# Norm of the first block inside attention, first expert tiles inside the last shared block, expert tiles in turns of two

## The chip, the core and the metric

One program runs on one core of a Trainium2 chip. The metric is the device time in microseconds of one execution. The kernel before took 1435.45 us (median of three runs, 1433.26 to 1438.29).

## What is computed

A one-layer language model tower in float32: an embedding with a LoRA term, causal attention with 16 heads, and a mixture of experts with a shared feed-forward part, each of the last two behind a layer norm and with a residual. 64 sequences of 128 tokens, width 256.

```python
h = W[x] + 2.0 * (A[x] @ B)                          # 50257 x 256 table, rank 16
h = h + attn(layernorm(h))                           # 16 heads of 16, causal, softmax
z = layernorm(h)
shared = (silu(z @ sg.T) * (z @ su.T)) @ sd.T        # 512 hidden
scores = sigmoid(z @ router_w.T); sb = scores + bias # 16 experts in 4 groups of 4
# 2 of 4 groups by the sum of their best two, then 4 of the 8 experts left; weights from scores, normalised
hidden = silu(z @ gate_w[e]) * (z @ up_w[e])         # 64 hidden per expert
routed = sum over chosen e of w[e] * (hidden @ down_w[e])
h = h + shared + routed
```

## The kernel before, in words

All matrix products are made with three float32r matmuls (high by high, high by low, low by high), so each operand is split into a high half on ScalarE and a low half on VectorE (names `high_...` and `low_...`). Each engine has its own list of instructions, written out by hand as Python loops; engines wait for each other with counting semaphores, and each engine runs its list strictly in order. There is no scheduler: the order of the calls is the order on the engine.

**Attention block.** 32 pairs of sequences; `body(i)` on each engine handles pair i. In the last pair (sequences 62 and 63) the calls for a following pair are left out. On VectorE it ends with the mask step of sequence 63, then normalising and splitting the attention of 62 (`norm_attention(a)`, `split_attention(a)`), the copy of the turned odd probabilities of 63 (`copy_turned(b, 1)`), the addition of 62, the reciprocal of 63 and so on to the addition of 63. On TensorE `project_out(62)` waits for the split, and the transposes of sequence 63's later probabilities stand behind it.

**Expert block, shared part.** It is a block of its own behind attention: all engines pass from one to the other when attention is done. 16 groups of four sequences (512 tokens); `block_of(g)` on each engine. A group's norm has a VectorE part (`measure`, `average`, `spread`: statistics, mean and variance), a GpSimd part (`root`) and a ScalarE part (`norm`, four activations into `rows`). From block 0 on the norm of the next group and the statistics of the one after lie inside the running block; groups 0 and 1 are measured ahead of the loop. TensorE turns the rows (`turn_x`), computes four gate and four up pieces, the logits, and the down products one piece behind. VectorE ranks and chooses the experts of each token, and places each token in two expert groups' regions of a table of rows in DRAM (`expert_rows`); GpSimd scatters the rows there, in eight indirect DMAs per group (`scatter`), plus pad rows (`scatter_pad`). Blocks 0 to 11 make part 0 of the regions, blocks 12 to 15 part 1. `tile_table` on VectorE computes where each 128-row tile of a part starts and which weights' column it takes; part 0's table is made in block 12, part 1's in the tile loop.

**Expert tiles.** 140 tiles of 128 rows (102 of part 0, 38 of part 1). SyncE loads a tile's rows into one of `XS` = 8 buffers `xs`. Per tile t, TensorE turns the rows (`turn_tile`, two transposes into one of two banks), makes gate and up for the four experts of a group at once (`gate_and_up`, six matmuls of 512 columns, at a column read from the table), turns the middle (`turn_mid`) and makes the result (`result`, six matmuls of 256 columns). ScalarE copies the turned tile (`high_tile`), makes the silu (`gated_tile`), the high half of the middle (`high_mid`) and copies the result to SBUF (`copy_result`); VectorE makes the products (`mid`, `weigh_mid`) and low halves (`low_tile`, `low_mid`). GpSimd adds the result to the output in DRAM with an indirect DMA that accumulates (`scatter_result`). The copy of result t waits until the scatter of result t-2 has landed (`result_in`), as they share a buffer. In the loop TensorE's order for tile t is gate and up of t, result of t-2, turn of t+2, turn of the middle of t-1:

```python
for t in range(ALL_TILES):
    gate_and_up(t, columns)
    if t == 0:
        sum_up(1)
        pe.wait_ge(table_step, TABLE_STEPS + 1)
        turn_tile(1)
    if t >= 2:
        result(t - 2, columns.pop(t - 2))
    if t + 2 < ALL_TILES:
        turn_tile(t + 2)
    if t >= 1:
        turn_mid(t - 1)
```

Ahead of it TensorE finishes block 15 with `down(15, 3)` and waits until the scores are out and VectorE has added block 15's last shared product; VectorE first places block 15's tokens (`weigh_and_place`), and GpSimd scatters that block's eight row sets ahead of the first result.

## Time and profile before

| | before |
|---|---|
| median of runs | 1435.45 us |
| the profiled execution | 1432.1 us |
| its span | 1430.3 us |
| mean granted TensorE clock | 0.986 |
| TensorE busy | 1354.5 us (95%) |
| VectorE busy | 1094.4 us (77%) |
| ScalarE busy | 945.9 us (66%) |
| GpSimd busy | 596.3 us (42%) |
| DMA, mean over the span | 58 GB/s |

Attention runs from the start of the span to about 680 us, the shared blocks to about 1033 us, the expert tiles to the end. The profile comes from one execution, so its times are read against 1432.1 us, not against the median. Engines: PE is TensorE's matmuls and PEld its weight loads, DVE is VectorE, ACT ScalarE, POOL GpSimd, SP SyncE.

### The profile page before, as it was taken

To read this page: it belongs to the slowest core of one execution; us is meant where nothing else is said; L and a number is where in the kernel's file an instruction comes from. 1 tells how busy PE (TensorE), PEld (TensorE's weight loads), DVE (VectorE), ACT (ScalarE), POOL (GpSimd) and SP (SyncE) were. 2 spreads that over 40 slices of the span, in tenths; PEclk is the share of its full clock that TensorE was granted. 3 is DMA by queue.
4 is the path that set the end of the run, shared out by engine and by line. 5 is a ranking of instruction groups with operands and counts; after the bars stand their busy time and mean duration, and the time that the engine had idled before them with its cause. 6 is when DMAs were issued, how large, how long until landed. Compare 5 with 4: busy or idle time off the path is not lost.

```text
span 1430.3 us, 37327 instructions
## 1 busy us (share of the span) xinstructions
PE 1354.5 (95%) x11076; PEld 1139.3 (80%) x11076; DVE 1094.4 (77%) x4760; ACT 945.9 (66%) x3316; POOL 596.3 (42%) x690
## 2 busy tenths in 40 slices
PE   4999999999999999998799999999889999999997
PEld 4888888888888888886688888878767887788786
DVE  4899999999999999997577777787655655566564
ACT  4898888889888889887455555545344454445453
POOL 4233223322333223320254544455466555565555
PEclk9999999999999999999799999999999999999999
DMA  1010001000010010000022222222346655566565
GB/s 58 23 26 25 15 26 26 26 14 26 26 26 18 22 26 26 22 22 2 9 91 87 72 87 83 72 78 92 119 97 103 104 99 99 100 103 100 97 101 76
DMA packets 66865, 83.11 MB, mean 58 GB/s; under 512 B 10192, under 2 KB 59760, under 8 KB 66544
## 3 DMA queue, kind: packets, MB, share of 16 engines
q0 software_dynamic: 32384, 47.29, 17.2%
q1 hardware_dynamic: 34288, 33.43, 8.1%
q8 instruction: 98, 1.61, 0.5%
q14 instruction: 95, 0.78, 0.2%
HBM read 33.94 MB, written 46.74 MB: 56 GB/s over the span
## 4 chain that ended last, share of the span: by engine, by line
PE 42%; DMA 4%; DVE 3%; issue 1%; ACT 1%; POOL 1%; POOLq 0%; ACTq 0%; DVEq 0%
PE gate_ps L1140 10%; PE out_ps L1164 6%; PE gate_ps L1080 6%; PE up_ps L1080 6%; PE out_ps L1092 6%; DMA out<-silu,xs 4%; PE misc_ps L1046 2%; PE up_ps L1153 2%; PE misc_ps L1039 1%; PE misc_ps L1126 1%; PE aux_ps L1126 1%; PE aux_ps L1062 1%; DVE xT L1417 0%; PE aux_ps L1053 0%; ACT silu L1546 0%
## 5 line engine op out<-in xcount | busy, mean ns | idle before, releaser
L661 ACT ACTIVATE probs<-probs,neg_max 128x128 f32<-128x128 f32 x1024 | 396.5, 391 | 24.0 <-DVE recip L484 17.1
L977 POOL DMA_INDIRECT out<-silu,xs x140 | 217.9, 1556 | 151.6 <-ACT silu L1546 143.5
L476 DVE CUSTOM_DVE_ANT_0 probs<-scores_ps,mask 128x128 f32<-128x128 f32 x1024 | 228.3, 281 | 11.9 <-issue 11.0
L1140 PE MATMUL gate_ps<-ffn_hi,xT 128*128 x560 | 211.5, 418 | 3.4 <-DVE xT L1417 3.4
L661 ACT ACTIVATION_READ_ACCUMULATOR probs<-probs,neg_max 128x1 f32 x1024 | 194.6, 190 | 0.0
L230 POOL TENSOR_TENSOR rstd<-var_eps,minus_half 128x2 f32<-128x2 f32 x32 | 23.2, 725 | 386.5 <-DVE var_eps L533 386.5
L346 PE MATMUL turn_ps<-ident,probs 128*128 128x128 f32 x1024 | 149.0, 278 | 6.5 <-ACT probs L661 3.8
L943 POOL DMA_INDIRECT expert_rows<-rows,slot_int x128 | 127.1, 993 | 39.5 <-issue 30.3
L1423 DVE TENSOR_TENSOR hid<-gate_ps,silu 128x256 f32<-128x256 f32 x140 | 59.3, 424 | 103.5 <-ACT silu L1536 103.4
L1536 ACT ACTIVATE silu<-gate_ps 128x256 f32<-128x256 f32 x140 | 53.8, 384 | 123.7 <-PE gate_ps L1140 123.6
L346 PEld LDWEIGHTS turn_ps<-ident,probs 128*128 128x128 f32 x1024 | 113.1, 141 | 27.0 <-issue 26.5
L335 PE MATMUL scores_ps<-kT,qT 32*128 32x256 f32 x1536 | 124.7, 294 | 7.1 <-issue 5.8
L335 PEld LDWEIGHTS scores_ps<-kT,qT 32*128 32x128 f32 x1536 | 99.7, 185 | 28.4 <-issue 23.3
L1140 PEld LDWEIGHTS gate_ps<-ffn_hi,xT 128*128 128x128 f32 x560 | 106.4, 190 | 18.3 <-issue 4.0
L1140 PE MATMUL gate_ps<-ffn_lo,xT 128*128 x280 | 113.1, 404 | 0.4 <-issue 0.4
L1546 ACT ACTIVATE silu<-out_ps 128x256 f32<-128x256 f32 x140 | 53.7, 384 | 83.3 <-PE out_ps L1164 63.6
L668 ACT ACTIVATE probs_T<-turn_ps 128x512 f32<-128x512 f32 x128 | 75.7, 592 | 37.8 <-PE turn_ps L346 33.0
L1164 PE MATMUL out_ps<-ffn_hi,hid_hi 128*128 x280 | 87.9, 314 | 12.2 <-DVE hid_lo L1435 11.9
L550 DVE COPY probs_T<-turn_ps 128x512 f32<-128x512 f32 x128 | 87.7, 685 | 10.0 <-PE turn_ps L346 10.0
L1164 PEld LDWEIGHTS out_ps<-ffn_hi,hid_hi 128*128 128x128 f32 x280 | 52.6, 188 | 47.3 <-issue 47.0
L1504 ACT ACTIVATE hid_hi<-hid 128x512 fp32r<-128x512 f32 x64 | 40.3, 630 | 72.0 <-DVE hid L1331 72.0
L1080 PE MATMUL gate_ps<-xT,ffn_hi 128*128 128x512 f32 x256 | 83.9, 409 | 0.3 <-DVE xT L1223 0.3
(196 smaller groups left out, 3604.2 us busy)
## 6 DMA issues: line engine op xcount, KB each, us to landing
xs<-expert_rows SPq DMA_DIRECT2D x140, 132.0 KB, 2.6
out<-h SPq DMA_DIRECT2D x16, 512.0 KB, 3.1
piece<-in_ffn_w SPq DMA_DIRECT2D x32, 144.0 KB
out<-silu,xs POOLq DMA_INDIRECT x140, 3.9
expert_rows<-rows,slot_int POOLq DMA_INDIRECT x128, 2.5
probs<-in_attn_w SPq DMA_DIRECT2D x1, 1024.0 KB, 5.4
a_rows<-in_lora_a,idx_pair POOLq DMA_INDIRECT x64
emb_rows<-in_emb,idx_pair POOLq DMA_INDIRECT x64, 2.8
```

Of the source, the lines that this page charges most:

```text
L335: mm = nc.tensor.matmul(scores_ps[g][:, c * 2 * P:(c + 1) * 2 * P].rearrange("p (e k) -> p e k", e=2), qT[r:r + 32, a, c, s * P:(s + 1) * ...
L346: mm = nc.tensor.transpose(turn_ps[g % 2][:, j * P:(j + 1) * P], probs[:, 4 * g + j, :], ident[:])
L476: last = nc.vector.tensor_tensor_reduce(probs[:, 4 * g + j, :], scores_ps[g][:, j * P:(j + 1) * P], mask[:], 1.0, NEVER, ALU.add, ALU.min, ...
L550: nc.vector.tensor_copy(probs_T[:, 4 * g:4 * g + 4, :], turn_ps[1][:].rearrange("p (j q) -> p j q", j=4)).then_inc(turn_odd_out, 1)
L661: last = nc.scalar.activation(probs[:, j, :], probs[:, j, :], ACT.Exp, bias=neg_max[:, j:j + 1], scale=-1.0, accum_out=sums[:, j:j + 1])
L668: nc.scalar.activation(probs_T[:, 4 * g:4 * g + 4, :], turn_ps[0][:].rearrange("p (j q) -> p j q", j=4), ACT.Copy).then_inc(turn_even_out, 1)
L943: nc.gpsimd.indirect_dma_start(out=rows_d, out_offset=at, in_=rows[:, b, t, :], in_offset=None).then_inc(scattered[b] if k else first_in, 16)
L977: nc.gpsimd.indirect_dma_start(out=out_d, out_offset=at, in_=silu[:, t % 2, D:2 * D], in_offset=None, compute_op=ALU.add).then_inc(result_ ...
L1080: mm = nc.tensor.matmul(ps[:], w[a][:, k, c * P:(c + 1) * P], xT[:, parity, b, k, :], start=(k == 0 and n == 0), stop=(k == KC - 1 and n = ...
L1092: mm = nc.tensor.matmul(out_ps[t // 2][:, (t % 2) * D:(t % 2 + 1) * D], hid_r[a][:, p % 2, t * P:(t + 1) * P], down_w[b][:, CH_ROUTED + p, :],
L1140: mm = nc.tensor.matmul(gate_ps[t % 2][:].rearrange("p (w n) -> p w n", w=2), xT[:, 0, a, k, at:at + P], both_w[b][:, :, k, bass.ds(column ...
L1164: mm = nc.tensor.matmul(out_ps[t % 2][:, 0:D], mid[a][:, t % 2, c * P:(c + 1) * P], whole[b][:, bass.ds(2 * column + (DOWN_AT + c * D), D) ...
```

## The change

It does three things, and moves what they need. The line numbers of the new code differ from those of the profile.

1. **The norm of block 0.** The norm's tiles and semaphores are made once for both blocks (`second_norm`), its steps become functions (`ln_measure`, `ln_average`, `ln_spread`, `ln_root`, `ln_norm`), and block 0's norm is called in attention's last pair: the VectorE part behind the last mask step, the root as GpSimd's last step, the four activations as ScalarE's last step. Its rows go to a buffer that attention used for embedding rows. The expert block starts with the turning of x; block 1 is measured behind the two low halves of x, and TensorE's wait for the router's weights and the constants moves from ahead of block 0 to its logits.
2. **The first tiles.** Tile 0 is turned behind block 15's last up, and gate 0 comes ahead of block 15's last down. VectorE's placing of block 15 is cut into five steps put behind turns of the tile loop; its row scatters and part 1's pads on GpSimd go one by one behind every second result from tile 13 on (`LATE_ROWS`). Part 1's table is cut into five steps as well, behind later turns. Part 0's pads are spread over blocks 13 to 15 instead of all in block 13.
3. **Turns of two.** The tile loop takes two tiles at a time: two gates, two results, two turns, two middles. There are four slots for turned tiles instead of two, and 10 buffers of rows instead of 8.

The core of the diff. Its pieces stand in this order: constants; attention on GpSimd, VectorE and ScalarE; the experts on GpSimd, on TensorE (inside the last block, then behind the blocks), on VectorE and on ScalarE.

```diff
-XS = 8
+XS = 10
+LATE_ROWS = 13
+ENDS_TILE = 7
+PADS_IN_BLOCK = {A_GROUPS + 1: (0, 1, 2), A_GROUPS + 2: (3, 4), A_GROUPS + 3: (5, 6)}
...
+        nc.gpsimd.memset(ln["minus_half"][:], -0.5).then_inc(ln["half_set"], 1)
+        pool.wait_ge(ln["half_set"], 1)
+        ln_root(nc, pool, ln, 0)
...
             if following:
                 low_q(i + 1)
                 low_k(i + 1)
+            else:
+                dve.wait_ge(added, SEQS - 2)
+                ln_measure(nc, ln, 0)
+                ln_average(nc, dve, ln, 0)
+                ln_spread(nc, dve, ln, 0)
             norm_attention(a)
             split_attention(a)
...
             copy_turned(b, 2)
+            if not following:
+                ln_norm(nc, act, ln, 0, ln["first_rows"])
...
-        for g in range(GROUPS + 1):
+        for g in range(GROUPS):
...
-            if g == A_GROUPS + 1:
-                for x in range(PADS_PER_PART):
-                    scatter_pad(0, x)
+            for x in PADS_IN_BLOCK.get(g, ()):
+                scatter_pad(0, x)
...
+        number_rows(GROUPS - 1)
         for t in range(ALL_TILES):
             if t >= 2:
                 scatter_result(t - 2)
-            if 3 <= t < 3 + PADS_PER_PART:
-                scatter_pad(1, t - 3)
+            late = (t - LATE_ROWS) // 2
+            if t >= LATE_ROWS and (t - LATE_ROWS) % 2 == 0 and late < 2 * GT + PADS_PER_PART:
+                if late % GT == 0 and late < 2 * GT:
+                    label(GROUPS - 1, late // GT)
+                if late < 2 * GT:
+                    scatter_row(GROUPS - 1, late // GT, late % GT)
+                else:
+                    scatter_pad(1, late - 2 * GT)
...
+                if p == 3 and not following:
+                    pe.wait_ge(scored, GROUPS)
+                    pe.wait_ge(tabled, 1)
+                    turn_tile(0)
...
-        down(GROUPS - 1, SHARED - 1)
-
-        pe.wait_ge(scored, GROUPS)
-        pe.wait_ge(tabled, 1)
-        turn_tile(0)
-        pe.wait_ge(shared_added, 2 * GROUPS)
         columns = {0: expert_column(0)}
-        for t in range(ALL_TILES):
-            gate_and_up(t, columns)
-            if t == 0:
-                sum_up(1)
-                pe.wait_ge(table_step, TABLE_STEPS + 1)
+        pe.wait_ge(silu_done, SHARED * GROUPS - 1)
+        for j in range(0, ALL_TILES, 2):
+            gate_and_up(j, columns)
+            if j == 0:
+                pe.wait_ge(step, STEPS * (GROUPS - 1) + 15)
                 turn_tile(1)
-            if t >= 2:
-                result(t - 2, columns.pop(t - 2))
-            if t + 2 < ALL_TILES:
-                turn_tile(t + 2)
-            if t >= 1:
-                turn_mid(t - 1)
-        turn_mid(ALL_TILES - 1)
+                down(GROUPS - 1, SHARED - 1)
+            gate_and_up(j + 1, columns)
+            if j == 2:
+                pe.wait_ge(shared_added, 2 * GROUPS)
+            if j:
+                result(j - 2, columns.pop(j - 2))
+                result(j - 1, columns.pop(j - 1))
+            for t in range(j + 4 if j else 2, min(j + 6, ALL_TILES)):
+                turn_tile(t)
+            turn_mid(j)
+            turn_mid(j + 1)
...
-        finish(GROUPS - 1)
-        low_tile(0)
-        read_ends(1)
-        for t in range(ALL_TILES):
-            mid(t)
-            weigh_mid(t)
-            if t == 0:
+        for j in range(0, ALL_TILES, 2):
+            mid(j)
+            weigh_mid(j)
+            if j == 0:
                 low_tile(1)
-            if t + 2 < ALL_TILES:
-                low_tile(t + 2)
-            if t >= 1:
-                low_mid(t - 1)
-            if t == 4:
-                tile_table(1)
-        low_mid(ALL_TILES - 1)
+                finish(GROUPS - 1)
+            mid(j + 1)
+            weigh_mid(j + 1)
+            for t in range(j + 4 if j else 2, min(j + 6, ALL_TILES)):
+                low_tile(t)
+            low_mid(j)
+            low_mid(j + 1)
+            if j == 0:
+                reduce_slots(GROUPS - 1)
+            if j == 2:
+                read_ends(1)
+            if j == 4:
+                place(GROUPS - 1)
...
+            if j == 18:
+                number_tiles(1)
...
-        for t in range(ALL_TILES):
-            gated_tile(t)
-            if t == 0:
+        for j in range(0, ALL_TILES, 2):
+            gated_tile(j)
+            if j == 0:
                 high_tile(1)
-            if t >= 2:
-                copy_result(t - 2)
-            if t + 2 < ALL_TILES:
-                high_tile(t + 2)
-            if t >= 1:
-                high_mid(t - 1)
+                act.wait_ge(hid_done, SHARED * GROUPS)
+            gated_tile(j + 1)
+            if j:
+                copy_result(j - 2)
+                copy_result(j - 1)
+            for t in range(j + 4 if j else 2, min(j + 6, ALL_TILES)):
+                high_tile(t)
+            high_mid(j)
+            high_mid(j + 1)

```

Three places of the new order. First VectorE in the last attention pair; the mask steps stand ahead of this piece, `stats` to `var_eps` are the norm of block 0, `attn_r` the split attention of sequence 62, and `probs_T` the copy of sequence 63. Before:

```order
L476 ISA probs,neg_max<-scores_ps,mask 128x128
L476 ISA neg_max 128x1
L494 COPY recip_rows<-attn_ps 128x256
L496 TENSOR_TENSOR attn<-attn_ps,recip_rows 128x256
L501 CAST attn_r<-attn 128x256
L503 TENSOR_TENSOR attn_r<-attn,attn_r 128x256
L550 COPY probs_T<-turn_ps 128x512
L545 TENSOR_TENSOR h<-attn_ps,h 128x256
```

After:

```order
L534 ISA probs,neg_max<-scores_ps,mask 128x128
L534 ISA neg_max 128x1
L135 BN_STATS stats<-h 128x6 x4
L143 BN_AGGR mean_var<-stats 128x2 x4
L149 TENSOR_SCALAR minus_mean<-mean_var 128x4
L150 TENSOR_SCALAR var_eps<-mean_var 128x4
L552 COPY recip_rows<-attn_ps 128x256
L554 TENSOR_TENSOR attn<-attn_ps,recip_rows 128x256
L559 CAST attn_r<-attn 128x256
L561 TENSOR_TENSOR attn_r<-attn,attn_r 128x256
L608 COPY probs_T<-turn_ps 128x512
```

Four rows (ten instructions) of the norm moved here from behind the end of attention, ahead of sequence 62's normalisation.

Second TensorE from block 15 to the first tile; the rows `out_ps<-ffn...` with 256 columns are down products (twelve in each call), those `gate_ps<-ffn...` tile gates, and `misc_ps<-ident,xs` the turn of tile 0. Before, behind the last up come two downs, and then:

```order
L1092 MATMUL out_ps<-ffn_hi,hid_hi 128x256
L1092 MATMUL out_ps<-ffn_lo,hid_hi 128x256
L1092 MATMUL out_ps<-ffn_hi,hid_lo 128x256
L1126 MATMUL misc_ps<-ident,xs 128x128 x2
L1131 TENSOR_LOAD table
L1131 ISA x2
L1140 ISA
L1140 MATMUL gate_ps<-ffn_hi,xT 128x512
L1140 REGISTER_ALU
L1140 MATMUL gate_ps<-ffn_lo,xT 128x512
L1140 MATMUL gate_ps<-ffn_hi,xT 128x512
```

After, from the last up to the first down behind it:

```order
L1141 MATMUL up_ps<-xT,ffn_hi 128x512 x2
L1141 MATMUL up_ps<-xT,ffn_lo 128x512
L1141 MATMUL up_ps<-xT,ffn_hi 128x512 x2
L1141 MATMUL up_ps<-xT,ffn_lo 128x512
L1199 MATMUL misc_ps<-ident,xs 128x128 x2
L1153 MATMUL out_ps<-ffn_hi,hid_hi 128x256
L1153 MATMUL out_ps<-ffn_lo,hid_hi 128x256
L1153 MATMUL out_ps<-ffn_hi,hid_lo 128x256
```

The turn of tile 0 now stands between the last up and the down of the third piece. Gate 0 follows that down, and the down of the last piece follows gate 0 and the turn of tile 1.

Third TensorE in the tile loop, from the end of a gate to the start of the next (`up_ps<-ident,hid` is the turn of a middle). Before, one tile:

```order
L1140 MATMUL gate_ps<-ffn_lo,xT 128x512
L1140 MATMUL gate_ps<-ffn_hi,xT 128x512
L1126 MATMUL aux_ps<-ident,xs 128x128 x2
L1153 MATMUL up_ps<-ident,hid 128x128 x2
L1140 ISA
L1140 MATMUL gate_ps<-ffn_hi,xT 128x512
L1140 REGISTER_ALU
L1140 MATMUL gate_ps<-ffn_lo,xT 128x512
L1140 MATMUL gate_ps<-ffn_hi,xT 128x512
```

After, behind the second gate of a turn (the first turn of the loop, which has four tile turns and no result yet):

```order
L1213 MATMUL gate_ps<-ffn_lo,xT 128x512
L1213 MATMUL gate_ps<-ffn_hi,xT 128x512
L1199 MATMUL misc_ps<-ident,xs 128x128 x2
L1199 MATMUL aux_ps<-ident,xs 128x128 x2
L1199 MATMUL misc_ps<-ident,xs 128x128 x2
L1199 MATMUL aux_ps<-ident,xs 128x128 x2
L1226 MATMUL up_ps<-ident,hid 128x128 x4
L1213 ISA
L1213 MATMUL gate_ps<-ffn_hi,xT 128x512
```

The middles of two tiles are turned in one piece, and the next gate follows both.

## Rows read from the trace of the kernel before

**Rows 1.** Page, 40 slices: granted TensorE clock in tenths.

```profile
PEclk9999999999999999999799999999999999999999
```

**Rows 2.** Timeline, start of the expert block: start us, us, engine, line.

```profile
680.60 1.41 DVE L1205 BATCH_NORM_STATS2 stats<-h 128x6 f32<-128x256 f32 x4 [0.32 <-PEq L110]
...
682.53 0.16 DVE L1218 TENSOR_SCALAR var_eps<-mean_var 128x4 f32<-128x4 f32 x1
...
686.29 1.11 PE L1039 MATMUL misc_ps<-ident,rows 128*128 128x128 f32 x4 [6.48 <-ACT rows L1474]
...
687.44 0.60 ACT L1481 ACTIVATE xT<-misc_ps 128x512 fp32r<-128x512 f32 x1 [0.90 <-PE misc_ps L1039]
...
688.98 0.68 DVE L1223 TENSOR_TENSOR xT<-misc_ps,xT 128x512 fp32r<-128x512 f32 x1
...
692.47 1.19 PE L1080 MATMUL gate_ps<-xT,ffn_hi 128*128 128x512 f32 x2 [0.29 <-DVE xT L1223]
```

**Rows 3.** Timeline, TensorE in the last pair of attention.

```profile
666.62 1.08 PE L365 MATMUL attn_ps<-probs_T,v_wide 128*32 128x128 f32 x32
...
669.49 0.97 PE L374 MATMUL attn_ps<-attn_w,attn_r 128*128 128x256 f32 x6 [0.77 <-DVE attn_r L503]
...
674.44 1.94 PE L365 MATMUL attn_ps<-probs_T,v_wide 128*32 128x128 f32 x32
```

**Rows 4.** Timeline, TensorE from block 15 to the first tiles.

```profile
1027.18 0.39 PE L1080 MATMUL up_ps<-xT,ffn_lo 128*128 128x512 f32 x1
...
1034.74 0.50 PE L1140 MATMUL gate_ps<-ffn_hi,xT 128*128 x1 [2.79 <-DVE xT L1417]
...
1036.37 0.77 PE L1140 MATMUL gate_ps<-ffn_lo,xT 128*128 x1 [0.44 <-issue]
...
1045.07 0.38 PE L1164 MATMUL out_ps<-ffn_hi,hid_hi 128*128 x1 [0.27 <-DVE hid_lo L1435]
```

**Rows 5.** Timeline, one steady tile, all engines.

```profile
1219.49 0.31 PE L1164 MATMUL out_ps<-ffn_hi,hid_hi 128*128 x1
...
1219.64 0.28 PE L1164 MATMUL out_ps<-ffn_lo,hid_hi 128*128 x1
...
1220.43 0.38 ACT L1546 ACTIVATE silu<-out_ps 128x256 f32<-128x256 f32 x1 [0.36 <-PE out_ps L1164]
...
1220.59 0.48 PE L1140 MATMUL gate_ps<-ffn_hi,xT 128*128 x1
...
1221.09 1.55 POOL L977 DMA_INDIRECT out<-silu,xs  x1 [1.07 <-ACT silu L1546]
...
1221.46 0.41 DVE L1435 TENSOR_TENSOR hid_lo<-up_ps,hid_hi 128x256 fp32r<-128x256 f32 x1
...
1222.11 0.31 PE L1164 MATMUL out_ps<-ffn_hi,hid_hi 128*128 x1
```

**Rows 6.** Timeline, ScalarE, copies of results 0, 12 and 136.

```profile
1046.09 0.38 ACT L1546 ACTIVATE silu<-out_ps 128x256 f32<-128x256 f32 x1 [0.87 <-PE out_ps L1164]
...
1084.24 0.38 ACT L1546 ACTIVATE silu<-out_ps 128x256 f32<-128x256 f32 x1 [0.41 <-PE out_ps L1164]
...
1418.18 0.38 ACT L1546 ACTIVATE silu<-out_ps 128x256 f32<-128x256 f32 x1 [0.39 <-PE out_ps L1164]
```

**Rows 7.** Timeline, GpSimd: a row scatter, two result scatters around a pad.

```profile
1035.88 0.96 POOL L943 DMA_INDIRECT expert_rows<-rows,slot_int  x1 [0.30 <-issue]
...
1052.74 1.57 POOL L977 DMA_INDIRECT out<-silu,xs  x1 [0.30 <-issue]
...
1056.27 1.57 POOL L977 DMA_INDIRECT out<-silu,xs  x1 [0.30 <-issue]
```

**Rows 8.** Waits from 1084 to 1420 us: us in total, times, longest.

```profile
ACT silu L1546 <- DMA out<-silu,xs: 12.2, 12, 1.9
```

**Rows 9.** Page, DMA issues: count, median us from issue to landing.

```profile
out<-silu,xs POOLq DMA_INDIRECT x140, 3.9
```

**Rows 10.** Chain of waits: start us, us, what.

```profile
1399.46 5.51 DMA out<-silu,xs
```

284 lines of the change are left out of this document (178 added, 106 removed).

## The prediction

> **What bounds the kernel now.** I read the slices of the page first, then the timeline at the three places where TensorE stops, then the expert tiles one by one. In the slices the granted clock is at 9 tenths or more in all but the twentieth, 679 to 715 us, which is the passage from attention to the expert block [rows 1]. Everywhere else TensorE is kept at its upper level by being busy, so a gain can only come from the places where it waits. There are four.
>
> *The passage.* When attention ends, nothing of the expert block has been prepared: 0.32 us later, at 680.60, the norm of block 0 starts, its VectorE part ends at 682.53 + 0.16, GpSimd's root and ScalarE's four normalisations follow, and TensorE's first transpose is at 686.29. The low half of x could follow ScalarE's high half at 687.44 + 0.60, but waits behind the norm of block 1 on VectorE until 688.98; the second half of the first gate starts at 692.47 [rows 2]. TensorE is at its lower level here: the last attend step of attention takes 1.94 us where the one before it took 1.08 [rows 3].
>
> *The first tiles.* The last up-projection of block 15 starts its last matmul at 1027.18. Tile 0's gate starts only at 1034.74, after 2.79 us idle, and result 0 at 1045.07; in between the lower level is back, a 512-column matmul taking 0.77 us where 0.39 is usual [rows 4].
>
> *Tiles 0 to 12.* A tile's period is 2.62 us, result to result [rows 5]. Copy 0 starts at 1046.09 and copy 12 at 1084.24 [rows 6]: 38.15 us where 12 x 2.62 = 31.4 would do, so 6.7 us are lost. GpSimd is what is late: with a pad between two result scatters their starts are 3.53 us apart [rows 7]; VectorE's table for the second part adds one stall.
>
> *Tiles 12 to 136.* Copy 136 starts at 1418.18 [rows 6]: 333.9 us for 124 tiles against 324.9, so 9.1 us are lost. ScalarE's copy waits 12 times for an earlier scatter to land, 12.2 us in all [rows 8]; median landing is 3.9 us from issue [rows 9], but single ones take 5.51 [rows 10]. In the old order only 0.24 us lie between the end of the low half of a tile's middle (1221.46 + 0.41) and the result that needs it (1222.11) [rows 5], so a late landing is soon TensorE's wait.
>
> **The change, part by part.**
>
> *Norm of block 0 in the last pair.* Removed after attention: 680.60 to 686.29, 5.7 us, and the 0.9 us for which low x waited behind block 1's norm (the new code measures block 1 later, under gate and up). Together -6.6 [rows 2]. Added: the same VectorE work, 2.09 us, behind the last mask and ahead of the normalisation of sequence 62. That is not free. Behind it on VectorE stand sequence 62's attention split and the odd copy of sequence 63, and TensorE's projection of 62, now at 669.49 after 0.77 us of waiting [rows 3], waits 2.1 longer, with the last transposes queued behind it. VectorE later had idle time before its reciprocal, so by stepping the chain on I get 0.9 us at the head selection. If the longer wait brings the lower level forward, the projection (0.97) and the transposes behind it nearly double and it is 2.4. I take 1.5. Net -5.1, between -5.7 and -4.2. GpSimd's root and ScalarE's four normalisations then lie under the last attend and cost nothing; GpSimd's constants start at the block and are needed only by the logits.
>
> TensorE: Matmul & The Clock Gate in the Trainium skill (section What's actually happening) says that the array is slow by default and that activity releases it; that speaks against the new wait, and rows 3 agree in kind: 1.94 against 1.08, behind waits shorter than the new one. By that rule alone the price is the 2.4 above and the sum 0.9 higher.
>
> *First tiles under block 15.* TensorE now turns tile 0 before the second-last down, runs gate 0 ahead of the last down and gate 1 behind it; block 15's placing on VectorE and its eight row scatters on GpSimd move behind, so neither stands ahead of tile 0. Stepping the new order through with the old durations from 1027.18 + 0.39: turn 0 (0.2), down (1.4), gate 0 from about 1029.25, turn 1, down (1.4), gate 1 from 1032.55 after 0.2 of waiting for VectorE's two tile products, four turns with 1.4 of waiting while VectorE weighs tile 1, two mids, gates 2 and 3, result 0 at about 1039.7. At that point gate 3, two turns and a mid (2.06) are further on than before at 1045.07, so the old place to compare is 1047.1: -7.4. If TensorE's shorter waits still bring the lower level, I lose half of what the old dip cost, 2.9: the other end is -4.5. The loads are no new wait: they already went out under block 15.
>
> *Late rows and pads.* One of 15 scatters goes behind every second result. A pair of results takes GpSimd 2 x (1.57 + 0.30) = 3.74 us, a row 0.96 + 0.30 [rows 7]: 5.0 in a turn of 2 x 2.62 = 5.24. A pad adds 3.53 - 1.87 = 1.66, so 5.4: GpSimd falls 0.2 to 0.3 behind in each of seven turns and catches up after. The new slack (below) takes most of that. VectorE's table, cut into five and put behind the turns, fits its idle time (eight instructions of about 0.42 in 5.24 us). I charge 1.0: -5.7, between -6.7 and -3.7.
>
> *Two tiles in a turn.* TensorE's work is the same, twelve matmuls and four transposes per tile, so nothing by itself (at most the longer first matmul of a result, 0.31 against 0.28 [rows 5], saved in every second tile: -2). What changes is slack. From copy to the end of the low middle it is 1.44 us (1220.43 to 1221.87 [rows 5]); with a second tile turn 1.72. The copy now starts 0.84 ahead of the next gate and two gates precede the result that waits: 2.9 + 0.84 - 1.72, about 2.0 us of slack for the old 0.24. Against that, the two scatters of a turn come together: the second is issued 1.80 us after its copy, where it was 0.66 [rows 5], lands 3.9 later, 0.46 after the next copy of that buffer is due, every turn. That lies inside 2.0. A landing of 5.51 just fits. Of the 9.1 lost I expect 6.0 back; the ends are 0 and -9.1.
>
> *End.* The last two scatters now wait for two that were issued together: +1.0 by stepping it through, between 0 and 2.
>
> *Unchanged, though it looks touched.* The table of the first part is only cut into functions; it is called in the same place of block 12, so that stall stays. Spreading block 13's pads touches GpSimd alone, under shared blocks in which TensorE does not wait.
>
> **Sum.** -5.1 - 7.4 - 5.7 - 6.0 + 1.0 = -23.2. The profiled execution took 1432.1 us, 3.35 less than the median of the runs, 1435.45. So 1408.9 on its scale and, on the median's, 1412.
>
> **Rivals.**
>
> *Landing becomes the bound (slower).* Copy, scatter, landing, copy of the same buffer is a loop: a turn cannot be shorter than landing + 0.66. At 3.9 that is 4.56 of 5.24; from 4.58 on it sets the turn, and from 4.94 on it eats all of the gain over 64 turns (0.36 each). Were 5.51 [rows 10] the rule, a turn would be 6.17, 0.93 longer: +60, about 1472. For it: scatters and loads now come in pairs. Against: the median is 0.7 below the point. DMA: Bandwidth & Descriptors in the Trainium skill (section Issuing engines are not separate DMA queues) says that all transfers share the same 16 engines and interleave, whoever issues them; that is the mechanism of this rival, and no row here prices it.
>
> *Only the edges gain.* The lower level comes at both edges, GpSimd's lag reaches TensorE, and steady tiles gain nothing: -4.2 - 4.5 - 3.7 + 2 = -10.4, 1425. For it: waits of 1.4 and 2.9 remain at the edges.
>
> *Everything is absorbed.* -5.7 - 7.4 - 6.7 - 9.1 - 2 = -30.9: 1404.5, or 1401 if the runs fall where the profile did.
>
> *The weave starves.* If tile 0's rows landed after its turn is due, the chain behind it would be the old one and -7.4 would be lost: 1419. Against it: the loads go out behind the store of block 14, early in block 15.
>
> **How the numbers follow.** The forecast with its own ends, weave included, gets 0.79; all absorbed below 1401, 0.05; only the edges or worse, 1425 to 1431, 0.06; landing as bound 0.10, of which 0.03 is near no change. The range is 1401 to 1425, which leaves out 2 in 10. What this kernel's measurement can tell from no change is about 0.3%, 4.3 us. Faster is 0.79 + 0.05 + 0.05 = 0.89, same 0.04, slower 0.07.
>
> **What would show it.** TensorE's first transpose of the expert block within 0.5 us of the last addition; head selection of sequence 63 later by 0.9 to 2.4; result 0 about 12 us earlier than before in absolute time; copies in pairs 5.24 us a turn, ScalarE waiting about 0.5 for a landing in each, TensorE hardly ever for a low middle; block 12's stall as before. I am wrong if turns last over 5.4 us, or if the landing median passes 4.6.

## The result, and the profile after

The changed kernel takes 1402.78 us (median of 4 runs, 1402.15 to 1403.35) where the kernel before took 1434.36 beside it (1432.36 to 1438.29): a ratio of 0.9776, 95% interval 0.9756 to 0.9796. The profiled execution took 1402.75 us, its span is 1401.0; before, the span was 1430.3. So 29.3 us went, where the prediction's sum was 23.2.

In the slices of the page the passage is still the only dip of the clock but the last slice, as in [rows 1]:

```profile
PEclk9999999999999999999799999999999999999998
```

To see where the time went, I divided both spans at the same five events of TensorE. The rows of these events and of a few between them in the changed kernel, from the timeline (start us, us, engine, line, what; in brackets the idle time before it and what ended it):

```profile
675.16 0.71 PE L418 MATMUL attn_ps<-recip_T,head_sel 16*128 16x128 f32 x4 [0.86 <-DVE recip_T L547]
...
678.97 1.65 PE L432 MATMUL attn_ps<-attn_w,attn_r 128*128 128x256 f32 x6 [1.78 <-DVE attn_r L561]
681.40 1.09 PE L1100 MATMUL misc_ps<-ident,first_rows 128*128 128x128 f32 x4 [0.79 <-PEq L114]
...
686.72 1.19 PE L1141 MATMUL gate_ps<-xT,ffn_hi 128*128 128x512 f32 x2 [0.29 <-DVE xT L1274]
...
1020.70 0.40 PE L1141 MATMUL up_ps<-xT,ffn_lo 128*128 128x512 f32 x1
...
1022.52 0.48 PE L1213 MATMUL gate_ps<-ffn_hi,xT 128*128 x1
...
1026.03 0.50 PE L1213 MATMUL gate_ps<-ffn_hi,xT 128*128 x1 [0.18 <-DVE xT L1527]
...
1029.61 0.41 PE L1199 MATMUL misc_ps<-ident,xs 128*128 128x128 f32 x2 [1.44 <-DVE xT L1527]
...
1033.42 0.28 PE L1237 MATMUL out_ps<-ffn_hi,hid_hi 128*128 x1
...
1035.81 0.48 PE L1213 MATMUL gate_ps<-ffn_hi,xT 128*128 x1
...
1056.15 0.48 PE L1213 MATMUL gate_ps<-ffn_hi,xT 128*128 x1
...
1380.79 0.50 PE L1213 MATMUL gate_ps<-ffn_hi,xT 128*128 x1
```

The last three are the gates of tiles 4, 12 and 138. The same three in the kernel before:

```profile
1048.88 0.48 PE L1140 MATMUL gate_ps<-ffn_hi,xT 128*128 x1
...
1074.11 0.48 PE L1140 MATMUL gate_ps<-ffn_hi,xT 128*128 x1
...
1415.72 0.48 PE L1140 MATMUL gate_ps<-ffn_hi,xT 128*128 x1
```

The other two events are the second half of the first gate (692.47 before [rows 2], 686.72 now) and block 15's last up (1027.18 before [rows 4], 1020.70 now).

| stretch | before | after | difference | predicted |
|---|---|---|---|---|
| start to second half of first gate | 692.47 | 686.72 | -5.75 | -5.1 |
| to block 15's last up | 334.71 | 333.98 | -0.73 | 0 |
| to the gate of tile 4 | 21.70 | 15.11 | -6.59 | -7.4 |
| to the gate of tile 12 | 25.23 | 20.34 | -4.89 | -5.7 |
| to the gate of tile 138 | 341.61 | 324.64 | -16.97 | -6.0 |
| to the end of the span | 14.58 | 20.21 | +5.63 | +1.0 |
| sum | 1430.30 | 1401.00 | -29.30 | -23.2 |

(The prediction's comparison points for the first tiles lie a little elsewhere; its -7.4 and -5.7 together stand against -11.5.) Four rows are about as predicted. Two are not, and they have opposite signs: the steady tiles gained 11 more, the end gave back 4.6 more. The first came with this in the waits from tile 16 on (us in total, times, longest us), where [rows 8] had 12.2 us in 12 waits:

```profile
ACT silu L1670 <- DMA out<-silu,xs: 95.9, 94, 2.4
...
PEld out_ps L1237 <- issue: 5.1, 11, 1.4
PEld gate_ps L1213 <- issue: 1.6, 6, 0.4
```

ScalarE's wait for landings grew eightfold, where the prediction had it grow less, and in this execution TensorE did not mind: the page has 3.3 us of waiting for a low middle in the whole program. The second and third row are weight loads (PEld) that were not there in time. The same view of the kernel before, from 1084 to 1415 us; the prediction took only its landings, not these lines:

```profile
PEld out_ps L1164 <- issue: 35.0, 121, 1.7
PEld gate_ps L1140 <- issue: 10.4, 53, 0.3
```

That is one late weight load in nearly each of its tiles. In the timeline an undisturbed tile took 2.62 us before; a turn of two now takes 5.08 in the median, so 2.54 a tile. Gate to result fell from 1.49 to 1.435, the result from 0.78 to 0.71 (medians of some 122 tiles and 61 turns); the transposes between them take 0.05 more. 126 tiles x 0.08 = 10.1 of the 17.0 is TensorE's own work, which I had put at nothing; the rest, 6.9, is stalls absorbed, where I had said 6.0.

The 10.1 rests on medians over the whole stretch; the 6.9 is the difference of two single executions. The runs below that leave the tile loop as it is (spread table, late norm, shifted code, old passage, GpSimd's wait) took 323.60, 324.61, 326.10, 331.52 and 330.65 us from the gate of tile 12 to that of 138, where this one took 324.64. In the two long ones TensorE waited for a low middle after all, 6.8 us in ten waits and 6.7 in nine, where it was 1.3 in two here. The row of GpSimd's wait (1050 to 1381 us):

```profile
PE out_ps L1239 <- DVE hid_lo L1551: 6.7, 9, 1.2
```

Late landings, for which ScalarE waits ahead of the high halves, are the likely source. Against 126 x 2.54 = 320.0 that leaves 3.6 to 11.5 us of stalls, and the kernel before had 11.5 (341.61 less 126 x 2.62).

### The profile page after: what moved, and what is told of

It reads as the page before. It is cut to its first block, busy times and chain, and to the rows that moved or that the text cites. A ratio compares the mean times of both kernels' runs of the same rounds, so it can differ in the third digit from the quotient of the medians.

```text
span 1401.0 us, 37326 instructions
## 1 busy us (share of the span) xinstructions
PE 1337.3 (95%) x11076; PEld 1148.8 (82%) x11076; DVE 1081.3 (77%) x4760; ACT 941.4 (67%) x3316; POOL 595.1 (42%) x690
## 4 chain that ended last, share of the span: by engine, by line
PE 45%; DMA 3%; DVE 2%; issue 1%; ACT 1%; POOL 0%; POOLq 0%; ACTq 0%; DVEq 0%
PE gate_ps L1213 12%; PE gate_ps L1141 6%; PE up_ps L1141 6%; PE out_ps L1237 6%; PE out_ps L1153 6%; DMA out<-silu,xs 3%; PE up_ps L1226 2%; PE misc_ps L1107 2%; PE misc_ps L1100 1%; PE misc_ps L1199 1%; PE aux_ps L1199 1%; PE aux_ps L1123 1%; POOL out L1036 0%; PE aux_ps L1114 0%; PE aux_ps L1126 0%
## 5 line engine op out<-in xcount | busy, mean ns | idle before, releaser
L1213 PE MATMUL gate_ps<-ffn_hi,xT 128*128 x560 | 193.2, 405 | 0.2 <-DVE xT L1527 0.2
L285 POOL TENSOR_TENSOR rstd<-var_eps,minus_half 128x2 f32<-128x2 f32 x32 | 23.2, 725 | 386.5 <-DVE var_eps L591 386.5
L1527 DVE TENSOR_TENSOR xT<-misc_ps,xT 128x256 fp32r<-128x256 f32 x70 | 29.7, 425 | 113.0 <-ACT xT L1655 113.0
L996 POOL DMA_INDIRECT expert_rows<-later_rows,slot_int x80 | 79.3, 991 | 23.9 <-issue 18.3
L1237 PE MATMUL out_ps<-ffn_hi,hid_hi 128*128 x280 | 79.5, 284 | 3.4 <-DVE hid_lo L1545 3.3
L534 DVE DVE_READ_ACCUMULATOR2_ANT neg_max<- 128x1 f32 x1024 | 82.4, 80 | 0.1
```

The source lines that it names most:

```text
L534: last = nc.vector.tensor_tensor_reduce(probs[:, 4 * g + j, :], scores_ps[g][:, j * P:(j + 1) * P], mask[:], 1.0, NEVER, ALU.add, ALU.min, ...
L996: nc.gpsimd.indirect_dma_start(out=rows_d, out_offset=at, in_=rows[b][:, t, :], in_offset=None).then_inc(scattered[b] if k else first_in, 16)
L1213: mm = nc.tensor.matmul(gate_ps[t % 2][:].rearrange("p (w n) -> p w n", w=2), xT[:, 0, a, k, at:at + P], both_w[b][:, :, k, bass.ds(column ...
L1237: mm = nc.tensor.matmul(out_ps[t % 2][:, 0:D], mid[a][:, t % 2, c * P:(c + 1) * P], whole[b][:, bass.ds(2 * column + (DOWN_AT + c * D), D) ...
```

## Experiments

All times of a kernel are medians with the ratio to the kernel before on the same chip. The first transpose of the expert block lies between 678.58 and 682.91 us in the runs that are alike up to there, 4.3 us apart, so differences of a few us are read from the stretches of the table; tiles 12 to 138 alone spread by 8 us, as said above.

**One tile in a turn.** The loops from tile 2 on as before, on three engines:

```diff
-        for j in range(0, ALL_TILES, 2):
-            gate_and_up(j, columns)
...
-            gate_and_up(j + 1, columns)
...
-                result(j - 2, columns.pop(j - 2))
-                result(j - 1, columns.pop(j - 1))
...
+        for t in range(2, ALL_TILES):
+            gate_and_up(t, columns)
...
+            result(t - 2, columns.pop(t - 2))
+            if t + 2 < ALL_TILES:
+                turn_tile(t + 2)
+            if t > 2:
+                turn_mid(t - 1)
```

> The changed kernel with its tiles again one in a turn from tile 2 on (gate t, result t-2, turn t+2, middle t-1, on all three engines); passage, weave, late rows and the ring of ten loads stay. Changed kernel: 1402.8 us, 2.54 us a tile in undisturbed turns. Theory (pairing itself made TensorE's tile shorter): undisturbed tiles 2.62 again, 0.08 x 136 = 10.9 more, 3 more of landing waits in tiles 12 to 136, some 3 less at the end: 1411 to 1415. Rival (pairing only absorbed stalls, as the prediction had it): undisturbed tiles stay at 2.54, +3 - 3, 1402 to 1404. Rival (the shorter tile comes from the ring of ten or from what was moved elsewhere): 1402 to 1404 too, with 2.54 a tile.

1417.71 us, ratio 0.9902 (0.9868 to 0.9936): 14.9 more than the changed kernel, 2.7 above the end of the theory's range and far from both rivals. Tiles of 2.62 again, results of 0.77; tiles 12 to 138 take 342.96, as before the change. So the shorter tile does come with the order of the tiles. The late weight loads are back:

```profile
PEld out_ps L1237 <- issue: 36.2, 113, 1.7
...
PEld gate_ps L1213 <- issue: 16.7, 80, 0.3
```

**Results apart.** Only TensorE's order, to ask whether it is the number of changes between gate and result:

```diff
-            gate_and_up(j + 1, columns)
             if j == 2:
                 pe.wait_ge(shared_added, 2 * GROUPS)
             if j:
                 result(j - 2, columns.pop(j - 2))
+            gate_and_up(j + 1, columns)
+            if j:
                 result(j - 1, columns.pop(j - 1))
```

> The changed kernel with TensorE alone in the order gate j, result j-2, gate j+1, result j-1, the turns of tiles and middles still in pairs; the other engines as they are. So TensorE changes between gate and result as often as in the kernel before, but a result's middle is still ready well ahead. Theory A (what cost 0.08 a tile was the change of phase itself): 2.62 a tile, 5.24 a turn, about 1413. Theory B (it was the tight wait: the result's first weights could not be loaded while the gate still ran, 0.07 a result): turns of 5.08 to 5.12, 1402 to 1406. If both count, the gate-to-result step (1.49 in the kernel before, 1.435 a tile in the changed one) shows A's share and the result's own length (0.78 against 0.71) B's.

1431.02 us, ratio 0.9996 (0.9976 to 1.0017): neither theory's number. The edit made a wait of its own: with one result fewer between gate j+1 and the transposes of its middle, these now wait for VectorE in every turn (same view, whole program):

```profile
PEld up_ps L1226 <- DVE hid L1540: 25.6, 69, 0.8
```

So its time decides nothing. Its pieces say something: although each result stands behind a gate again, it lasts 0.71 or 0.73 in the median, not 0.78. That speaks for the tight wait and left the question open for a cleaner run (middles first, below).

**Four result buffers.** ScalarE alternates over four; GpSimd still waits for scatter t-2:

```diff
+    def result_rows(t):
+        return later_rows[:, t % 2, 0, 0:D] if t % 4 >= 2 else silu[:, t % 2, D:2 * D]
...
-            need(act, result_in[t % 2], 16 * (t // 2))
+            need(act, result_in[t % 2], 16 * (t // 2 - 1))
```

> The changed kernel with four result buffers on ScalarE's side instead of two (two more in rows that block 13 and 14 no longer use); GpSimd still issues scatter t only when t-2 has landed. Theory: ScalarE's 107 us of waiting for landings are nearly all slack; gone, they give back only what TensorE loses in disturbed turns (6.2 us over 62 turns) and part of the end (the copies of tiles 138 and 139 waited 2.9 and 1.5 us): 1394 to 1399. Rival: GpSimd, which waits for the same landings, now holds the loop: ScalarE's wait for landings is gone but nothing else moves, 1402 to 1404. Rival: scatters bunch up and land later, over 1404.

1400.28 us, ratio 0.9784 (0.9749 to 0.9818): no difference that these runs can tell from 0.9776. The time lies between the theory's range and the rival's. Tiles 12 to 138 took 322.83, 1.8 less, which is inside the spread of this stretch. ScalarE's wait for landings is all but gone (6.2 us), and nearly nothing else with it: in the changed kernel's profile it was slack. What is late next shows in the timeline: TensorE's turning of a tile waits, three times, for its load, which waits for the scatter of ten tiles ago.

```profile
1267.33 0.44 PE L1202 MATMUL aux_ps<-ident,xs 128*128 128x128 f32 x2 [0.64 <-DMA xs<-expert_rows]
...
1304.04 0.44 PE L1202 MATMUL aux_ps<-ident,xs 128*128 128x128 f32 x2 [0.90 <-DMA xs<-expert_rows]
```

**Spread table.** The stall that the change left in block 12:

```diff
-            if g == A_GROUPS:
-                count_tiles(0)
-                end_tiles(0)
-                pass_groups(0)
+            if g == A_GROUPS + 2:
                 jump_groups(0)
-                number_tiles(0)
```

The five calls now stand in blocks 13 and 14, two ahead of hidden(g, 1), two at the block's end, jump_groups behind rank_groups(14).

> The changed kernel with the table of the first part no longer in one piece on VectorE in block 12, but its five pieces in blocks 13 and 14, where VectorE waits. Theory: block 12 takes 25.70 us from logits to logits where its neighbours take 20.75; it falls to 20.75 and nothing else moves: 1397.8, 4.95 less. Rival: the pieces stall blocks 13 and 14 by as much as they are long (5.5 us in all): 1402 to 1404.

1396.84 us, ratio 0.9759 (0.9720 to 0.9797). From the logits of block 12 to those of block 13 it was 25.70 us in the changed kernel:

```profile
936.66 1.55 PE L1107 MATMUL misc_ps<-xT,router_w 128*128 128x512 f32 x6
...
957.45 0.63 PE L1100 MATMUL misc_ps<-ident,later_rows 128*128 128x128 f32 x4 [2.92 <-DVE xT L1274]
...
961.60 0.70 PE L1141 MATMUL gate_ps<-xT,ffn_hi 128*128 128x512 f32 x2 [0.93 <-DVE xT L1274]
962.36 1.56 PE L1107 MATMUL misc_ps<-xT,router_w 128*128 128x512 f32 x6
```

Both waits are gone and the stretch is 20.71:

```profile
935.80 1.31 PE L1107 MATMUL misc_ps<-xT,router_w 128*128 128x512 f32 x5
...
956.51 1.55 PE L1107 MATMUL misc_ps<-xT,router_w 128*128 128x512 f32 x6
```

From the first logits to block 15's last up it is 327.60 against 332.56, so blocks 13 and 14 did not pay for it: the theory's number.

**Old passage.** Block 0's norm moved back to the start of the expert block: ln_measure, ln_average, ln_spread, ln_root and ln_norm out of the last pair.

> The changed kernel with block 0's norm back behind attention, at the start of the expert block on VectorE, GpSimd and ScalarE; block 1's norm stays under gate and up. Theory: attention's last pair gets back the 1.4 us by which the norm held up its head selection, and the first transposes wait 5.7 us again for the norm: +4.3, 1407 (between +3.5 and +5.3). Rival (the passage hardly gained, because the hold-up and the lower clock ate it): within 1.5 of the changed kernel, 1401 to 1404.

1409.65 us, ratio 0.9831 (0.9811 to 0.9850): 6.9 more by the medians, above the theory's range; the profiled execution is the slowest of the four (1413.53) and one of the two with long tiles. From attention's last projection to the first logits it is 14.68 us, against 9.17 in the changed kernel and 15.73 before; so 5.5 of the passage is this norm, and the other 1.05 goes to what stays moved here too, block 1's norm above all. That half of the theory holds.

The other half does not: the 1.4 us of hold-up in the last pair did not come back. From the head selection of 62 to that of 63 it is 7.76 us in the kernel before, 9.30 in the changed one, and 9.31 with the norm out of the way. TensorE, before:

```profile
665.98 0.71 PE L360 MATMUL attn_ps<-recip_T,head_sel 16*128 16x128 f32 x4 [0.17 <-DVE recip_T L489]
...
673.74 0.77 PE L360 MATMUL attn_ps<-recip_T,head_sel 16*128 16x128 f32 x4 [0.86 <-DVE recip_T L489]
```

The changed kernel, with the start of the norm on VectorE (the second selection, 675.16, is shown above):

```profile
665.86 0.94 PE L418 MATMUL attn_ps<-recip_T,head_sel 16*128 16x128 f32 x4 [0.17 <-DVE recip_T L547]
666.73 1.94 PE L423 MATMUL attn_ps<-probs_T,v_wide 128*32 128x128 f32 x32
...
667.51 1.40 DVE L135 BATCH_NORM_STATS2 stats<-h 128x6 f32<-128x256 f32 x4
```

Old passage:

```profile
665.71 0.99 PE L415 MATMUL attn_ps<-recip_T,head_sel 16*128 16x128 f32 x4 [0.17 <-DVE recip_T L544]
666.62 1.94 PE L420 MATMUL attn_ps<-probs_T,v_wide 128*32 128x128 f32 x32
...
675.02 0.71 PE L415 MATMUL attn_ps<-recip_T,head_sel 16*128 16x128 f32 x4 [0.86 <-DVE recip_T L544]
```

In both the second-last attend takes 1.94 us, at the lower level (granted 0.57 from 666 to 670 us), where the kernel before took 1.08 [rows 3]; in the changed kernel that is before its norm begins. ScalarE's last exponential of sequence 63 then starts 7.1 us behind the head selection of 62 in both, 5.5 before. So this pair of profiles shows no price for the norm in the last pair. In the last run below the clock stays up through that attend (1.00 from 666 to 670 us), and the two selections are 8.52 apart, 0.76 more than before.

**No weave.** Block 15 finished before tile 0 is turned, its rows scattered ahead of the results.

```diff
-                if p == 3 and not following:
...
-                    turn_tile(0)
...
+        down(GROUPS - 1, SHARED - 1)
...
+        turn_tile(0)
         columns = {0: expert_column(0)}
```

> The changed kernel with block 15 finished before tile 0 is turned (its last down, its placing on VectorE and its eight row scatters ahead of the tiles, as before), pairs, ten loads and late pads kept. Theory: from the last up of block 15 to the gate of tile 2 it is 15.98 us in the kernel before and 9.84 in the changed one; 6.1 of that comes back, and GpSimd's eight rows ahead of the first result hold up some of the next turns: +6 to +9, 1409 to 1412. Rival (the slack of two tiles in a turn would have covered a late start): under +4, below 1407.

1407.81 us, ratio 0.9834 (0.9809 to 0.9860), 5.0 more. From block 15's last up to the gate of tile 4 it is 20.76 against 15.11: the weave is worth 5.65, no more is lost in the tiles behind (20.51 against 20.34 to tile 12). A little under the +6.

**Late norm.** The same norm behind the last turn_recip of attention instead of ahead of norm_attention(62).

> The changed kernel with the norm of block 0 on VectorE not ahead of sequence 62's normalisation but behind the last reciprocal copy of sequence 63, where VectorE waits 2.13 us. Theory: the head selection of sequence 63 comes 0.9 to 1.4 us earlier relative to the last mask and the norm still ends before the last addition: -0.9 to -1.4, 1401.5. Rival: ScalarE's four normalisations now end after the last addition and the transposes wait for them: 0 or some + 1, 1403 to 1404.

1402.43 us, ratio 0.9788 (0.9769 to 0.9807): no difference. VectorE no longer holds TensorE up (the projection of 62 waits for nothing), and still nothing is gained. The windows of the last pair (stretch, its length, busy us of PE, PEld, DVE, ACT, POOL with counts, granted clock, DMA share, GB/s), first with the norm late:

```profile
668.30:671.40 3.10, 1.60 (x11) 1.19 (x11) 1.20 (x3) 3.10 (x17) 0.00 (x0) 1.00 0.02 5
671.40:676.40 5.00, 4.22 (x41) 3.15 (x41) 2.98 (x13) 0.36 (x1) 0.90 (x1) 0.51 0.00 0
```

and in the changed kernel:

```profile
671.20:675.80 4.60, 2.80 (x20) 2.24 (x20) 2.13 (x5) 4.60 (x17) 0.03 (x1) 1.00 0.02 4
675.80:681.40 5.60, 3.04 (x39) 2.32 (x39) 1.99 (x5) 0.06 (x1) 0.04 (x1) 0.56 0.00 0
```

With the norm late, the last transposes, the head selection and the whole last attend run at 0.51, the lower level of 1.2 GHz; with the norm early, the upper level lasts until the last attend has begun. It would be wrong to put that down to the norm's place: in the run with the spread table the norm stands early, and the same window has this:

```profile
671.40:676.40 5.00, 4.15 (x41) 2.97 (x41) 1.00 (x4) 2.26 (x5) 0.00 (x0) 0.52 0.00 0
```

At this equal clock the norm's place still makes no difference: from the head selection of 62 to attention's last projection it is 14.30 with the norm late, 14.13 and 14.33 with it early (spread table, no weave). What sets the pace in all three is ScalarE, busy without a break in the first window shown (3.10 of 3.10): its last exponential of sequence 63 starts 6.76 to 6.83 us behind the head selection of 62, and VectorE's reciprocal waits for it. The norm on VectorE lies beside that path.

**All three.** Four buffers, spread table and late norm together.

> The changed kernel with the four result buffers, the table of the first part in five pieces in blocks 13 and 14, and the norm behind the last reciprocal copy. Theory: the gains add up, 4.95 (block 12: 25.70 to 20.75) + 1.4 + 2.8 (tiles and end, as read from the four buffers alone): 1393 to 1395 on the scale of 1402.8, a ratio of 0.971 to the kernel before. Rival: with the stall in block 12 gone, the other two gain nothing: 1397, 0.975.

1396.66 us, ratio 0.9750 (0.9730 to 0.9769): the rival's number. Only the table's gain adds up; tiles 12 to 138 take 324.65, as in the changed kernel, so even the 1.8 of the four buffers did not repeat.

**Two runs on the end.** What GpSimd does when the program ends, from the rows of its last line (engine, what, ns, start), in the kernel before and in the changed one; SyncE's branch there starts when the last scatter has landed:

```profile
L113 POOLq DRAIN  x1: 4606/4606/4606, 1425.5 to 1425.5; - x1
L113 SPq COMPARE_BRANCH  x1: 41/41/41, 1429.3 to 1429.3; - x1
```

```profile
L117 POOLq DRAIN  x1: 8101/8101/8101, 1392.7 to 1392.7; - x1
L117 SPq COMPARE_BRANCH  x1: 41/41/41, 1396.7 to 1396.7; - x1
```

The drain ends 0.8 us after the landing before and 4.1 after it now. It ends about 4.1 after it in every variant but the second of these two, with one tile in a turn too, so it is not the scatters in pairs. Both runs start from the spread table (1396.84 us): 32 spare memsets in GpSimd's program ask whether its place in the code matters; a wait for the landings ahead of GpSimd's end asks whether it is the scatters in flight.

```diff
+        for k in range(32):
+            nc.gpsimd.memset(spare[:, k:k + 1], 0.0)
```

> The kernel with the spread table (1396.8 us, ratio 0.976) with 32 spare one-column memsets more in GpSimd's program, ahead of its block loop, so that everything behind them stands 32 instructions later. What is asked: at the end of the program GpSimd's last drain takes 8.0 to 8.3 us in every changed kernel and 4.6 in the kernel before, and ends 4.1 us after the last landing where it was 0.8. Theory (it depends on where GpSimd's program ends in its code): the drain changes length, to about 4.6, and the time falls by 3.3 to 3.5 us: 1393.4. Rival (it goes with something else in the program): 8.0 to 8.3 again and 1396 to 1398.

1398.56 us, ratio 0.9768 (0.9729 to 0.9807); the drain is 8178 ns. The place in the code, at least by this shift, is not it.

```diff
         scatter_result(ALL_TILES - 1)
+        for k in range(2):
+            pool.wait_ge(result_in[k], 16 * (ALL_TILES // 2))
```

> The kernel with the spread table, and GpSimd itself waiting for the last two landings before its program ends, so that its drain starts with nothing in flight. Theory (the 4.1 us behind the last landing is a fixed piece of work of GpSimd that starts when its queue is empty): the drain follows the landing and the end still comes some 4 us after it: 1396 to 1398. Rival (the drain is long because it starts while scatters are in flight): it ends about 0.8 us after the last landing, 3.3 less: 1393.5.

1402.99 us, ratio 0.9787 (0.9752 to 0.9822): over both ranges, and 6.2 above the spread table. In the profiled executions 7.0 of the difference lie in tiles 12 to 138 (330.65 for 323.60), which the edit does not touch, so the time decides nothing; the rows at the end do.

```profile
L117 POOLq COMPARE_BRANCH  x1: 46/46/46, 1395.5 to 1395.5; - x1
...
L117 POOLq DRAIN  x1: 5827/5827/5827, 1395.6 to 1395.6; - x1
```

With nothing in flight the drain still takes 5.8 us and ends 5.9 after the landing, not 0.8: the rival is out. The theory's 4 is not met either. The last scatters on GpSimd in the kernel before and in the changed one:

```profile
1425.73 1.55 POOL L977 DMA_INDIRECT out<-silu,xs  x1 [0.73 <-ACT silu L1546]
```

```profile
1392.91 1.54 POOL L1036 DMA_INDIRECT out<-silu,xs  x1 [0.39 <-ACT silu L1670]
```

From the end of that issue to the end of the drain it is 2.8 us before and 6.3 now. The numbers fit work of GpSimd's own that begins when the last scatter is issued and that waiting first only starts later; no run tries this by itself. Why it was 2.8 and is now about 6 stays open.

**Middles first.** The run that settles the steady tiles: one tile in a turn, with the middle ahead of the tile on all three engines, here TensorE's:

```diff
             result(t - 2, columns.pop(t - 2))
-            if t + 2 < ALL_TILES:
-                turn_tile(t + 2)
             if t > 2:
                 turn_mid(t - 1)
+            if t + 2 < ALL_TILES:
+                turn_tile(t + 2)
```

> The kernel with one tile in a turn (1417.7 us, 2.62 us a tile undisturbed, result 0.77) with the two middle transposes of tile t-1 ahead of the turning of tile t+2 on TensorE, ScalarE and VectorE, so that the low half of a middle is ready some 0.5 us earlier; as many changes of phase as before. Theory (the tight wait for the middle costs TensorE 0.07 to 0.08 a tile, because the result's weights, and the gate's instructions behind the table load, can't be fetched ahead): undisturbed tiles of 2.54 to 2.56, results of 0.71, and fewer stalls by late landings: 1402 to 1409. Rival (it is the number of changes between gate, result and transposes): 2.62 again, 1414 to 1418. Rival (the tile two ahead is now late instead): over 1418.

1402.93 us, ratio 0.9784 (0.9758 to 0.9810), where one tile in a turn with the old order took 1417.71. Tiles of 2.54, results of 0.71, with just as many changes of phase. The low half of a middle is now ready 0.3 us before the result's first weight load (1220.06 + 0.42 and 1220.78). The late loads at the gate are gone, at the result 21 of 113 are left:

```profile
PEld out_ps L1237 <- issue: 11.8, 21, 1.7
```

Two exchanged steps per engine give what the turns of two gave.

**Middles first, with buffers and table.**

> One tile in a turn with the middles first (1402.9 us, 2.54 undisturbed and 2.60 on average over 120 tiles), with the four result buffers and the table of the first part in pieces in blocks 13 and 14. Theory: block 12 gives 4.95; with four buffers ScalarE waits for no landing, and with one tile in a turn a load is due only two turns ahead of its use out of a ring of ten, so landings reach TensorE hardly at all: the 0.06 a tile that landings still cost, some 7 us over the tiles, mostly goes: 1390 to 1393, ratio 0.970. Rival (landings hold GpSimd and the loads as they did in the paired kernel with four buffers): block 12's gain alone, 1397 to 1398, 0.975.

1389.55 us (5 runs, 1388.13 to 1391.15), ratio 0.9693 (0.9671 to 0.9715): faster than both kernels, 13 us under the changed one. Gates of tiles 12 and 138:

```profile
1048.40 0.48 PE L1216 MATMUL gate_ps<-ffn_hi,xT 128*128 x1
...
1369.21 0.48 PE L1216 MATMUL gate_ps<-ffn_hi,xT 128*128 x1
```

320.81 us for 126 tiles, 0.8 more than 126 x 2.54. Middles first alone lost 8.4 in this stretch, which the table does not touch, so here the four buffers pay; they were not tried in this order without the table. A likely reason: behind the gate of tile t, tile t + 2 is turned here, t + 3 and t + 4 in the turns of two, so a load from the ring of ten has longer. TensorE waits for no load in this stretch, and one late weight load is left.

## Why the prediction was nearly right, and where it was wrong

*Norm of block 0 in the last pair.* Right in what it takes away: -5.75 against -5.1, first transpose 0.33 us after the last addition (680.65 + 0.42); the run with the old passage gives 5.5 for it. The price of 1.5 was met by luck: the head selection came 1.4 us later (675.16 for 673.74), but it comes as late without the norm (9.31 us behind that of 62, against 9.30). The lower level was there at the second-last attend, before the norm began, and ScalarE's exponentials were late with it. From the head selection of 62 to the first logits the kernel before took 27.91 and the changed one 22.29; the other runs with the norm in the same place took 21.39 to 23.74, so this draw is one of -4.2 to -6.5.

*First tiles under block 15.* Right. Stepping gave result 0 at 1039.7 on the old time base, 1033.2 with block 15's end 6.48 earlier; it is at 1033.42, and the waits are the 0.2 and 1.4 that were stepped (0.18, 1.44). The upper level of the clock held (1.00 from 1020.7 to 1033.4), so the -4.5 did not come. The run without the weave gives 5.65 for it.

*Late rows and pads.* Right in sum with the term ahead of it, -11.5 for -13.1.

*Two tiles in a turn.* Near in what I argued and wrong in a sentence beside it. Stalls absorbed: 6.9 for 6.0, in a stretch that spreads by 8 us between executions, so the closeness is partly luck. ScalarE's wait for landing: 95.9 / 62 turns = 1.5 us, not 0.5. The 94 waits show that both copies of a turn waited, where I had reckoned one, and the turn became 0.16 shorter. In this execution that was harmless, in the two long ones probably not. The failed step is "TensorE's work is the same ..., so nothing by itself (at most the longer first matmul of a result, 0.31 against 0.28 [rows 5], saved in every second tile: -2)". I took the 0.24 us between low middle and result as slack that cost nothing as long as it stayed above zero. It cost 0.08 a tile: the result's first weights could be loaded only when the low half was there, so they came too late to hide behind the gate's last matmul, and the gate's load behind the table read came 0.2 late too. Before, the first weights of a result began 0.08 us before its first matmul (1222.11 [rows 5]):

```profile
1222.03 0.19 PEld L1164 LDWEIGHTS out_ps<-ffn_hi,hid_hi 128*128 128x128 f32 x1 [0.20 <-issue]
```

In the changed kernel they began 0.23 before it:

```profile
1223.57 0.19 PEld L1237 LDWEIGHTS out_ps<-ffn_hi,hid_hi 128*128 128x128 f32 x1
...
1223.80 0.28 PE L1237 MATMUL out_ps<-ffn_hi,hid_hi 128*128 x1
```

The run with the middles first shows that it is the wait and not the number of changes of phase; it also puts another transpose next to the gate, which was not tried apart. Why the table read stalls the gate only in the tight order is read from its place in the program; it was not tried by itself. TensorE: Matmul & The Clock Gate in the Trainium skill (section Architectural detail: the array is 16× 32×32, not 1× 128×128) says that TensorE's queue can pull weight loads ahead of matmuls in flight. The two traces agree: the load runs 0.23 us ahead where its data is ready, and the kernel before shows what is lost where it is not.

*End.* A part of the mechanism was right, and the larger part was missing. Of +5.6, 3.3 is GpSimd's drain, which has nothing to do with scatters in pairs. The other 2.3 are the pairs and landings, just above the +1.0 with its end at +2: from the gate of tile 138 to the last landing it is 13.6 us before, 15.9 now, and 13.8 with one tile in a turn.

*Rivals.* Landing did not become the bound, though it came near: nine landings in the chain of waits last 3.74 to 4.45 us, and at a turn of 5.08 the point is 4.42, not 4.58. With four buffers, where ScalarE hardly waits for it, the turn is 5.08 too, so TensorE set it. "Everything is absorbed" named the right total for the wrong reason.

So 29.3 us went for a sum of 23.2: 10.1 of TensorE's own gain was missing in it, and 4.6 more at the end hid part of that. The other 3 between 1412 and 1402.8 are the scale: the runs of the changed kernel fall where its profile does, those of the kernel before lay above theirs.

## What to carry to other kernels

A semaphore that arrives just in time was not free on TensorE. Read its weight loads (PEld) in the waits, not only its matmuls: a hundred waits of 0.2 to 0.3 us put down to issue, one in each turn, meant here that weights were not loaded ahead, and moving the producer half a microsecond earlier may be worth more than a new loop. Before building a longer turn for slack, try exchanging two steps in the short one. And when more buffers gain nothing, look for what waits for the same event next; here they paid only in the order in which TensorE waited for no load. Last, read a stretch that no edit touched in several runs before explaining a few us in it: the same tile loop took 323.6 to 331.5 us.

## What the hardware did that I had not expected

GpSimd's drain at the program's end took 4.6 us in the kernel before and 7.8 to 8.3 in each changed kernel whose GpSimd did not wait first, 5.8 where it did, whatever the order of the tiles, the number of result buffers or 32 more instructions; 3.3 us at the end of a program, of unknown cause.

TensorE's clock fell at different moments in attention's last pair of kernels that are alike up to there: the granted clock went to the lower level for good 7.6 us behind the head selection of 62 with the spread table and 10.6 behind it in the changed kernel (0.52 from 671.4 to 676.4 us there, 1.00 from 671.2 to 675.8 here). From the head selection of 62 to the first logits such kernels took 21.39 to 23.74 us; that spread is larger than VectorE's 2.1 us of norm.
